# Attention passes of a graph network: the order of VectorE's additions and the place of ScalarE's share

### What is the reference?

```python
# second layer, twice, 4 heads
e = leaky_relu(el[src] + er[dst])
e_max = segment_max(e, dst)
ex = exp(e - e_max[dst])
alpha = ex / segment_sum(ex, dst)[dst]
out = segment_sum(z[src] * alpha[:, :, None], dst)
...
# third layer, three times, 8 heads
scores = sum(Q[dst] * kt, axis=-1) / scale * mu[l].T[edge_type]
e = exp(scores - segment_max(scores, dst)[dst])
agg = segment_sum(V[src] * (e / segment_sum(e, dst)[dst])[..., None], dst)
```

### What does the change do?

In the four-head passes the order names the 16 additions one by one (`a0` to `a15`) where `A0` to `A7` named them in pairs, and a new branch performs a single one. Two additions stand between the weighings `W1` and `W2`, three between `W2` and `W3`, single ones around `B`, `L`; `a12` to `a15` stand behind `D3`. In the 8-head passes ScalarE's multiplications of the last two columns become the function `own_share`, called in the next iteration behind the first `columns` call; the last window's is called behind the loop.

```diff
-    ORDER_V_SUMS = order("W0 t W1 A0 A1 W2 A2 A3 W3 B L A4 A5 A6 D1 A7 D2 D3")
+    ORDER_V_SUMS = order("W0 t W1 a0 a1 W2 a2 a3 a4 W3 a5 B a6 L a7 a8 a9 D1 a10 a11 D2 D3 a12 a13 a14 a15")
...
+                    def own_share(w):
+                        e.wait_ge(s_ex, w + 1)
+                        for c in (WC - 2, WC - 1):
+                            for h in range(HD):
+                                v = ring[:, w % RW, c, h * HW:(h + 1) * HW]
+                                last = nc.scalar.activation(v, v, ACT.Copy, scale=ring[:, w % RW, c, D + h:D + h + 1])
+                        last.then_inc(s_mp, 1)
+
                     columns(0)
                     columns(1)
                     for w in range(nw):
                         if w + 1 < nw:
                             columns(2 * w + 2)
+                        if dots and w:
+                            own_share(w - 1)
                         rows(w, 0)
...
-                        if dots:
-                            e.wait_ge(s_ex, w + 1)
-                            for c in (WC - 2, WC - 1):
-                                for h in range(HD):
-                                    v = ring[:, w % RW, c, h * HW:(h + 1) * HW]
-                                    last = nc.scalar.activation(v, v, ACT.Copy, scale=ring[:, w % RW, c, D + h:D + h + 1])
-                            last.then_inc(s_mp, 1)
+                    if dots:
+                        own_share(nw - 1)
...
                             elif w and kind == "A":
                                 for n in units(p):
                                     add(w - 1, tl, n)
+                            elif w and kind == "a":
+                                add(w - 1, tl, p)
```

### What did one profiled run look like?

One profiled execution on the slowest core, in us unless ns is written; L12 is line 12 of the kernel. 1 busy time (PEld: TensorE's weight loads), 2 busy tenths in 40 slices (PEclk: granted clock), 3 DMA queues, 4 the chain that ended last, 5 costly groups with the idle time before them and its releaser, 6 DMA issues. The chain is left out here.

```text
span 6272.4 us, 87581 instructions
## 1 busy us (share of the span) xinstructions
PE 4717.0 (75%) x24003; PEld 3605.8 (57%) x24003; DVE 3875.7 (62%) x9168; ACT 3547.8 (57%) x8843; POOL 3726.5 (59%) x3964
## 2 busy tenths in 40 slices
PE   4656577767776777668887997888997888896675
PEld 3555444445554555456665885666885666773443
DVE  7322333347776677769997438998447998563333
ACT  2444343335554555367775666776676776556554
POOL 0777677747772777337774327775226776116775
PEclk6555565667777777689988998888998988897665
DMA  1111233345553555347776127776227777224334
GB/s 56 63 56 56 89 106 105 105 104 134 134 133 68 134 134 134 73 165 236 235 235 166 53 81 231 233 232 181 61 70 223 236 233 204 83 88 127 105 105 101
DMA packets 392077, 841.54 MB, mean 134 GB/s; under 512 B 92954, under 2 KB 203452, under 8 KB 388164
## 3 DMA queue, kind: packets, MB, share of 16 engines
q0 software_dynamic: 209680, 603.03, 34.9%
q1 hardware_dynamic: 173696, 228.71, 11.4%
q10 hardware_dynamic: 8243, 4.30, 0.2%
HBM read 727.80 MB, written 107.96 MB: 133 GB/s over the span
## 5 line engine op out<-in xcount | busy, mean ns | idle before, releaser
L700 POOL DMA_INDIRECT ring<-tab_kv,idx_i x1392 | 1320.4, 949 | 483.0 <-issue 397.9
L1119 PE MATMUL pp<-ring,oh 128*128 128x256 f32 x1760 | 775.5, 592 | 323.6 <-DMA ring<-tab_h,idx_i 124.8
L700 POOL DMA_INDIRECT ring<-tab_z,src_i x880 | 836.1, 950 | 285.7 <-issue 254.7
L769 PE MATMUL pp<-ring,X 128*128 128x264 f32 x2784 | 826.0, 442 | 106.2 <-DVE ring L930 84.9
L1119 PEld LDWEIGHTS pp<-ring,oh 128*128 128x128 f32 x1760 | 459.8, 286 | 639.2 <-DMA ring<-tab_h,idx_i 224.4
L1253 DVE TENSOR_TENSOR acc<-acc,pp 128x256 f32 x880 | 370.6, 421 | 729.7 <-PE pp L1119 659.4
L938 DVE TENSOR_TENSOR acc<-acc,pp 128x264 f32 x1576 | 672.5, 427 | 236.7 <-PE pp L769 143.8
L726 PE MATMUL pq<-Qs,oht 128*128 x6816 | 709.6, 245 | 77.5 <-ACT oht L800 56.1
L726 PEld LDWEIGHTS pq<-Qs,oht 128*128 128x128 bf16 x6816 | 572.9, 104 | 269.9 <-issue 115.4
L930 DVE TENSOR_TENSOR ring<-ring,pc 128x1024 f32<-128x1024 f32 (+1 forms) x568 | 644.4, 1135 | 129.9 <-PE pc L746 129.9
L769 PEld LDWEIGHTS pp<-ring,X 128*128 128x128 f32 x2784 | 559.7, 214 | 245.9 <-DVE ring L930 92.3
(11 more groups left out here) (356 smaller groups left out, 8538.3 us busy)
## 6 DMA issues: line engine op xcount, KB each, us to landing
oht<-lo_row_p SPq DMA_DIRECT2D x174, 256.0 KB
tab_kv<-X SPq DMA_DIRECT2D x100, 384.0 KB
oht<-lo_row_s SPq DMA_DIRECT2D x110, 256.0 KB, 3.7
drow<-in_dst SPq DMA_DIRECT2D x25, 1024.0 KB
tab_h<-hs SPq DMA_DIRECT2D x25, 1024.0 KB, 4.4
ring<-tab_kv,idx_i POOLq DMA_INDIRECT x1392, 4.2
tab_kv<-room SPq DMA_DIRECT2D x50, 384.0 KB, 2.8
ring<-tab_z,src_i POOLq DMA_INDIRECT x880, 3.1
```

The lines of the kernel that those rows point to most:

```text
L700: nc.gpsimd.indirect_dma_start(out=ring[:, w % RW, c, :], out_offset=None, in_=table, in_offset=bass.IndirectOffsetOnAxis(ap=idx[:, w * WC ...
L769: last = nc.tensor.matmul(pp[n % NB][:, 0:W8], oh[:, w % 2, UC * n + c, :], ring[:, w % RW, UC * n + c, 0:W8], start=(c == 0), stop=(c == ...
L1119: last = nc.tensor.matmul(bank[:, c * D:(c + 1) * D], oh[:, b, 2 * k + c, :], ring[:, b, k, c, :], start=True, stop=True)
```

### How fast was the old version?

| what | value |
|---|---|
| time, median of 3 runs | 6270.18 us (6267.5 to 6270.19) |
| profiled execution: its own time | 6275.1 us |
| profiled execution: its span | 6272.4 us |
| TensorE (PE) busy | 4717.0 us, 75% |
| VectorE (DVE) busy | 3875.7 us, 62% |
| ScalarE (ACT) busy | 3547.8 us, 57% |
| GpSimd (POOL) busy | 3726.5 us, 59% |
| granted TensorE clock, mean | 0.779 |
| first to last gather issue, both four-head passes (L700, tab_z) | 1355.3 to 2572.6 us |
| first to last gather issue, the three 8-head passes (L700, tab_kv) | 2808.5 to 5310.5 us |

### What happened to the run time?

The kernel now needs 0.95% less time.

The changed kernel takes 6211.07 us (median, 6202.47 to 6214.85) against 6268.84 us for the kernel before on the same chip. The ratio is 0.9905, with a 95% interval of 0.9892 to 0.9918: 57.8 us less, 0.9%. The profiled execution's span fell from 6272.4 to 6208.3 us, by 64.1 us.

A forecast was written before the change was run, and what follows sets the result against it. GpSimd's 20.0 us for 16 gathers was to bind the four-head passes once VectorE's cycle fell to 18 us. 6270 less 60 (30 us for each of two passes), with 0 for the 8-head passes, gave 6210 us, range 6195 to 6240.

The forecast's parts named there:

- GpSimd's 20.0 us for 16 gathers are a floor: In the four-head passes, VectorE's cycle was to fall from 21.0 to 18 us, so that GpSimd's 20.0 us binds.
- The last scores come 10 us behind the last gather instead of 40: At the end of each four-head pass, the lag was to shrink to roughly 10 us: 30 us a pass, 60 for two.
- Spreading the additions: In the four-head windows, spreading the other additions was to save perhaps 0.8 us more of the waits between additions.
- The chain of the maximum keeps its length: In the four-head windows, the chain was to stay as long as before, with VectorE's cycle estimated at 18 us.
- Moving ScalarE's share: In the 8-head passes, ScalarE's share is needed only by the last sum: counted as 0, 5 us either way.
- The way to the other side: Four additions hold all PSUM buffers; 0.5 us a cycle over 54 windows costs 27 us: 6297 us; slower by over 0.2%: 0.03.

### Why was the prediction right?

The prediction was 6210 us with a range of 6195 to 6240; 6211.07 us were measured, 57.8 us less than before. The mechanism came out as forecast. That the time agrees to 1 us is in part luck: the sum took 60 us off for the lag of the last scores behind the last gather, where the trace has 54 us, and left out 7 us that came mostly from one more wait.

The main cause is this: in the four-head passes VectorE's cycle of 21.0 us a window was the longest and fell behind GpSimd, which issues 16 gathers in 20.0 us. Four of the 16 additions now run while VectorE would have waited about 2 us a window for the exponentials; that wait fell from 45.7 to 0.4 us in 500 us of the first pass. Its own cycle is then 17.1 us, the gathers bind, and the last scores come 12.7 us behind the last gather instead of 40.4. With that move alone, the additions still in pairs, the kernel took 6212.03 us against 6272.85 before, a ratio of 0.9904 where the whole change gave 0.9905. With the whole new order and ScalarE's share in its old place it took 6205.79 us, and the intervals of the two overlap.

Point by point:

- *GpSimd's 20.0 us for 16 gathers are a floor that cuts the gain short.* Right. VectorE's own cycle fell by 3.9 us, the cycle measured by 1.0 us, and 3 us a window became a wait for gathers. With 2.5 us of spare VectorE work added to each window of the changed kernel, the kernel took 31.0 us more, not the 140 us or so by which 55 windows would have grown had VectorE set the pace. Nearly all of it are gathers that had grown longer: GpSimd was busy with them for 28.6 us more. With 5 us added the cycle was 22.0 us and 102.9 us came on top, since VectorE's cycle was the longer one again.
- *The last scores come 10 us behind the last gather instead of 40, 30 us for each pass.* Right in total, 31.8 and 29.5 us in the trace, but made up otherwise. The lag fell to 12.7 us in the first pass and 12.5 in the second, which is 27.7 and 26.3 us less. The other 4.1 and 3.2 us weren't in the sum. Most of it is the wait ahead of the last rescaling, which the moved additions also fill: 3.7 us before and 0.6 us after in the first pass, 4.2 and 0.6 us in the second.
- *Spreading the additions saves about 0.8 us of a cycle.* Right in size: with single additions but none behind the last scan the mean cycle fell by 0.75 us, from 21.1 to 20.3, and the kernel took 6230.69 us. Beside the move no gain from it is resolved: the move alone brings the cycle to the floor, and 6.2 us lie between the kernel with the move alone and the one with the whole new order.
- *The chain of the maximum keeps its length, and VectorE's cycle comes to 18 us.* The chain is what turns the scores into exponentials, from the scans on VectorE over TensorE and ScalarE. The cycle was 17.1 us, and the term that was mis-sized is the chain. Its steps on TensorE became shorter. From the first matmul behind the last scan to the last one that the rescaling waits for it took 4.1 us before (1618.5 to 1622.6 us) and 2.7 us after (1603.7 to 1606.4 us). The windows views of the stretch ahead of the chain and of the chain, before and then after, show why. The first busy time is TensorE's, and the figure behind the five engines is its granted clock.

```profile
1615.00:1618.50 3.50, 0.84 (x13) 0.63 (x11) 3.29 (x16) 0.00 (x0) 2.76 (x3) 0.80 0.63 147
1618.50:1622.60 4.10, 3.48 (x14) 2.66 (x14) 1.25 (x2) 2.06 (x5) 2.92 (x4) 0.50 0.49 140
```

```profile
1600.00:1603.60 3.60, 3.60 (x32) 2.68 (x32) 3.39 (x16) 0.00 (x0) 2.84 (x3) 0.65 0.43 113
1603.60:1606.40 2.80, 2.20 (x22) 1.64 (x18) 2.17 (x7) 1.48 (x4) 2.00 (x3) 1.00 0.54 140
```

  Before, TensorE ran out of work while VectorE made its last additions and the scans (0.84 us busy in the 3.5 us ahead), and the chain ran at 1.2 GHz. After, it had work up to the chain (3.60 us busy in 3.6), and the chain ran at 2.4 GHz. It is so in the other windows too. In 1400 to 1900 us TensorE sat idle for a mean of 2.7 us ahead of the chain before, and hardly at all after (0.2 us in all). The chain's matmul that VectorE's first weighing waits for took 474 ns before and 330 ns after (medians in this stretch). It took 331 ns with the move alone, and 473 ns with single additions and none moved, so the move brought it. VectorE's wait ahead of the rescaling fell from 20.9 to 1.1 us in these 500 us. Before, then after:

```profile
DVE acc L920 <- PE pc L756: 20.9, 24, 0.9
```

```profile
DVE acc L925 <- PE pc L756: 1.1, 6, 0.2
```

  This is some 0.8 us more of a cycle than was counted. The floor swallows it in all windows that wait for gathers.
- *Moving ScalarE's share is worth 0, 5 us either way.* Right: alone it gave a ratio of 0.9998 (0.9988 to 1.0007).
- *The way to the other side: the four additions leave all four PSUM buffers full over the chain, so that the next window's first sums and first weighing start late.* It didn't come about. The first weighing starts 2.3 us behind the start of the operation that follows the last scan (1603.55 to 1605.88 us), where it started 2.2 us behind it before (1618.38 to 1620.62 us). The first sums start 3.8 us behind it (1607.34 us), where it was 4.3 us (1622.64 us).

### What carries over to other kernels?

Before a cycle is shortened, find the next engine's own rate, here GpSimd's 1.25 us a gather. The gain is the lag that built up between the two over a pass, 28 us here, and one last wait of 3 us, not the sum of what was taken out, which was nearly 4 us in each of 27 cycles. Fill the wait inside the slowest engine's own chain with its independent work first: four additions moved behind the last scan did what the whole reordering did, but for at most some 6 us that the runs don't resolve. Once another engine binds, leave the first one alone, and see whether what it does slows that one down.

### What did the runs show of the hardware?

A VectorE operation with both inputs in SBUF held up a gather that GpSimd issued beside it. Two additions of 128x1024 elements in each window, both inputs in SBUF, stretched one gather of the window from 0.95 to between 1.16 and 1.81 us, in 17 windows of the first pass that were read, and the mean over 880 gathers from 949 to 982 ns. The stretched gather ended 2.03 to 2.05 us behind the start of the pair each time, and the next one took 0.95 us. With four such additions the mean was 967 ns, and no window that was read had more than one gather stretched. So the price did not grow with the amount of such work. A likely reason is that the gathers come every 1.25 us and the additions every 1.25 us (5.00 us for four), so that a gather once held up keeps in step with them; no run tests that. The kernel's own weighings, as large but with one input in PSUM, leave the gathers beside them at 0.95 us; spare work with an input in PSUM was not run.

The Trainium skill, "SBUF — State Buffer", section "Who interferes with whom", states that a `tensor_tensor` with both inputs in SBUF contends with GpSimd's reads. The trace agrees, with 1.75 us against 0.95. The same section infers that such an operation doesn't stall the building of a DMA's descriptors. The gather here, which also reads its row numbers from SBUF, was stretched; the trace doesn't show in which of its parts, so it doesn't decide on that inference.

TensorE's clock in a chain of small matmuls depended on what stood before the chain. It was granted 0.50 behind 3.5 us with 0.84 us of work, and 1.00 behind 3.6 us of unbroken work, and the same matmuls took 4.1 against 2.7 us.
